# First head group of a two-graph attention kernel: scores from 32-row parts of q and k, warming matmuls, another order of loads

### What is the reference?

```python
# graph attention (12 heads of 32), then residual and layernorm
q, k, v = (split_heads(x @ W + b) for W, b in ((Wq, bq), (Wk, bk), (Wv, bv)))
scores = einsum('bhqd,bhkd->bhqk', q, k) / sqrt(32) + beta * adj
scores = where(adj > 0, scores, -9e15)
probs = softmax(scores, axis=-1)
x = layernorm(x + merge_heads(probs @ v))
# two layers of a second graph network (not touched by the change)
...
```

### What does the change do?

- Group 0 has no stacks. Its scores multiply 32 rows (one head) of q's parts with 32 rows of k's parts, in three passes, four heads per query tile: 12 matmuls of 32x128 by 32x512 into four banks (three score banks and ps_o).
- q_first and k_first, four buffers of their own, hold the parts of group 0. The copies into the stacks are gone, and the third place of k's stack of group 1 is filled by DMA and no longer by ScalarE.
- Matmuls of the identity (14 at the start, then 3, 1, 0, 3) go to ps_o ahead of and between the first projections.
- The small loads (bq, bk, beta) are issued by ScalarE; the adjacency of graph 0 comes in tiles 0, 1, and 2 to 3, and Wv's load no longer stands behind the stacks.
- The splits of the rest of Wq and Wk and of Wv, the projections and the v tiles of group 0 have other places. The first half of the v products of group 0 moves from tile 14 to tile 16. The first bias takes two VectorE steps instead of three.

```diff
-    PE_Q = {1: (0, 1, 2), 2: (9, 10, 11), 3: (at(1, 3), at(1, 5), at(1, 7))}
+    PE_Q = {1: (0, 1, 2), 2: (11, 12, 13), 3: (at(1, 3), at(1, 5), at(1, 7))}
-    PE_K = {1: (2, 3, 4), 2: (11, 12, 13)} | ...
-    HI_Q = {1: 3, 2: 12, 3: at(1, 8), 4: at(2, 6), 5: at(3, 6)}
-    HI_K = {1: 5, 2: 14, 3: at(1, 12), 4: at(2, 12), 5: at(3, 14)}
+    PE_K = {1: (3, 4, 5), 2: (12, 13, 14)} | ...
+    HI_Q = {1: 3, 2: 14, 3: at(1, 8), 4: at(2, 6), 5: at(3, 6)}
+    HI_K = {1: 6, 2: at(1, 0), 3: at(1, 12), 4: at(2, 12), 5: at(3, 14)}
-    PE_V0 = ((5, 5, 6), (6, 7, 7), (8, 8, 9), (9, 9, 10))
-    DVE_V0 = (7, 8, 10, 11)
-    W_V = (1, 2)
-    PE_PV = (14, 6)
+    PE_V0 = ((5, 5, 6), (7, 7, 8), (8, 9, 9), (9, 10, 10))
+    DVE_V0 = (7, 9, 10, 11)
+    W_K, W_V = 2, (4, 4)
+    WARM = (14, 3, 1, 0, 3)
+    PE_PV, FIRST_PV = (14, 6), at(1, 0)
...
+    def score_bank(T):
+        if T < SUBS:
+            return ps_o if T % HG == HG - 1 else ps_s[T % HG]
+        return ps_s[T % 3]
...
                 for ready, s in ((hi, 0), (lo, 1)):
-                    if G == 1 and stacked is k_stacked and s == 1:
-                        continue
                     sp.wait_ge(ready, G + 1)
...
-        for dst, src in ((bq_col, bq), (bk_col, bk)):
-            sp.dma_start(dst[:, :], src).then_inc(loads, 16)
-        sp.dma_start(beta_neg[:, :], beta.partition_broadcast(P)).then_inc(loads, 16)
-        load_adj(0, slice(0, 2), adj_first)
+        load_adj(0, slice(0, 1), adj_first[0])
         load_columns(stage1, Wq, slice(P, D), wq_staged[1])
+        load_adj(0, slice(1, 2), adj_first[1])
         load_columns(wk_stage, Wk, slice(P, D), wk_staged[1])
-        sp.wait_ge(q_hi, 1)
-        for place in (0, 2):
-            for j in range(HG):
-                sp.dma_start(q_stack[0][place * HD:(place + 1) * HD, j, :].bitcast(F32),
-                             q_part[0][j * HD:(j + 1) * HD, :].bitcast(F32)).then_inc(q_stacked, 16)
         load_columns(wv_stage, Wv, slice(0, D), wv_staged)
+        load_adj(0, slice(2, NT), adj_loaded[0])
         sp.dma_start(bv_row[:, :], bv.partition_broadcast(P)).then_inc(bv_loaded, 16)
-        load_adj(0, slice(2, NT), adj_loaded[0])
...
+        def first_scores(n):
+            wait(pe, masked, n * HG)
+            for n_pass, (s, t) in enumerate(((0, 0), (1, 0), (0, 1))):
+                if n == 0:
+                    pe.wait_ge((k_hi, q_lo, k_lo)[n_pass], 1)
+                for j in range(HG):
+                    rows = slice(j * HD, (j + 1) * HD)
+                    last = nc.tensor.matmul(score_bank(j)[:, :], q_first[s][rows, n * P:(n + 1) * P], k_first[t][rows, :],
+                                            start=(n_pass == 0), stop=(n_pass == 2))
+                    if n_pass == 2:
+                        last.then_inc(s_done, 1)
+
+        def keep_warm(times):
+            for _ in range(times):
+                nc.tensor.matmul(ps_o[:, 0:P], ident[:, :], ident[:, :], start=True, stop=True)
...
+                if T == FIRST_PV and h == 0:
+                    for m in range(NT):
+                        times_v(0, 0, m)
+                if t == tile and G >= h and T != PE_PV[0]:
...
+        pe.wait_ge(ident_ready, 2)
+        keep_warm(WARM[0])
         for w, hi, lo, to, done in ((w_q, wq_hi, wq_lo, ps_w[0], q_done), (w_k, wk_hi, wk_lo, ps_w[1], k_done)):
...
+        keep_warm(WARM[4])
...
         first_hi(w_q, stage1, slice(0, P), SCALE, wq_staged[0], wq_hi)
-        for c in range(DC):
+        split_x(0, 0)
+        for dst, src in ((bq_col, bq), (bk_col, bk)):
+            act.dma_start(dst[:, :], src).then_inc(loads, 16)
+        act.dma_start(beta_neg[:, :], beta.partition_broadcast(P)).then_inc(loads, 16)
+        for c in range(1, DC):
             split_x(0, c)
         first_hi(w_k, wk_stage, slice(0, P), 1.0, wk_staged[0], wk_hi)
         act.wait_ge(consts, 3)
-        part_hi(0, ps_w[0], q_done, bq_col, q_part, q_stacked, q_hi)
+        part_hi(0, ps_w[0], q_done, bq_col, q_first, q_stacked, q_hi)
+        part_hi(0, ps_w[1], k_done, bk_col, k_first, k_stacked, k_hi)
         first_hi(w_q, stage1, slice(P, D), SCALE, wq_staged[1], wq_rest_hi)
-        part_hi(0, ps_w[1], k_done, bk_col, k_part, k_stacked, k_hi)
-        place(0, k_part[0], k_hi, k_stack[0], 0)
-        place(0, k_part[1], k_lo, k_stack[0], 2)
-        first_hi(w_k, wk_stage, slice(P, D), 1.0, wk_staged[1], wk_rest_hi)
...
+        part_lo(0, ps_w[0], q_hi, bq_col, q_first, q_stacked, q_lo)
         first_bias(0)
-        part_lo(0, ps_w[0], q_hi, bq_col, q_part, q_stacked, q_lo)
-        place(q_part[1], q_lo, q_stack[0], 1)
-        part_lo(0, ps_w[1], k_hi, bk_col, k_part, k_stacked, k_lo)
-        place(k_part[0], k_hi, k_stack[0], 1)
-        first_lo(w_q, stage1, slice(P, D), SCALE, wq_rest_hi, wq_rest_lo)
+        part_lo(0, ps_w[1], k_hi, bk_col, k_first, k_stacked, k_lo)
         for T in range(TILES):
             G, t = divmod(T, SUBS)
             mask(T)
             if T == 0:
+                first_lo(w_q, stage1, slice(P, D), SCALE, wq_rest_hi, wq_rest_lo)
+            if T == 2:
                 first_bias(1)
```

More of the change, by code:

```diff
@@ L143, in build @@
     up_names = [[(f"up{u}_{t}", [P, N - t * P]) for t in range(NT)] for u in range(NB)]
-    (qs0, ks0), (aT0, *up0), (e_part_last,) = over(
-        [("q_stack0", stack_shape, F32R), ("k_stack0", stack_shape, F32R)],
+    part_names = [(f"{side}_{part}_first", [P, N], F32R) for side in ("q", "k") for part in ("hi", "lo")]
+    first_parts, (qs0, ks0), (aT0, *up0), (e_part_last,) = over(
+        part_names, [("q_stack0", stack_shape, F32R), ("k_stack0", stack_shape, F32R)],
         [("aT0", [P, NT, N])] + up_names[0], [("e_part_last", [P, 2, NT, N], F32R)])
@@ L161, in build @@
     q_part, k_part = (q_hi_part, q_lo_part), (k_hi_part, k_lo_part)
+    q_first, k_first = first_parts[0:2], first_parts[2:4]
     bias, v_sb = (bias0, bias1), (v0, v1)
@@ L181, in build @@
     xT_loaded, xn_loaded = [sem(f"xT_loaded{c}") for c in range(DC)], sem("xn_loaded")
-    adj_first, adj_loaded = sem("adj_first"), [sem(f"adj_loaded{u}") for u in range(NB)]
+    adj_first, adj_loaded = [sem(f"adj_first{n}") for n in range(2)], [sem(f"adj_loaded{u}") for u in range(NB)]
     a_loaded = [sem(f"a_loaded{u}") for u in range(NB)]
@@ L195, in build @@
     q_hi, q_lo, k_hi, k_lo, v_out = sem("q_hi"), sem("q_lo"), sem("k_hi"), sem("k_lo"), sem("v_out")
-    placed_act, placed_dve = sem("placed_act"), sem("placed_dve")
     q_stacked, k_stacked = sem("q_stacked"), sem("k_stacked")
@@ L227, in at @@
         return group * SUBS + t
-    ACT_PLACE = 10
-    PE_Q = {1: (0, 1, 2), 2: (9, 10, 11), 3: (at(1, 3), at(1, 5), at(1, 7))}
+    PE_Q = {1: (0, 1, 2), 2: (11, 12, 13), 3: (at(1, 3), at(1, 5), at(1, 7))}
     PE_Q |= {G: tuple(at(G - 2, t) for t in (0, 1, 2)) for G in (4, 5)}
-    PE_K = {1: (2, 3, 4), 2: (11, 12, 13)} | {G: tuple(at(G - 2, t) for t in ((8, 9, 10) if G < 5 else (11, 12, 13))) for G in (3, 4, 5)}
-    HI_Q = {1: 3, 2: 12, 3: at(1, 8), 4: at(2, 6), 5: at(3, 6)}
-    LO_Q = {1: 3, 2: 13, 3: at(1, 9), 4: at(2, 7), 5: at(3, 7)}
-    HI_K = {1: 5, 2: 14, 3: at(1, 12), 4: at(2, 12), 5: at(3, 14)}
-    LO_K = {1: 5, 2: 15, 3: at(1, 13), 4: at(2, 13), 5: at(3, 15)}
-    PE_V = (tuple(at(1, t) for t in (1, 2, 3)), tuple(at(2, t) for t in (1, 2, 3)),
+    PE_K = {1: (3, 4, 5), 2: (12, 13, 14)} | {G: tuple(at(G - 2, t) for t in ((8, 9, 10) if G < 5 else (11, 12, 13))) for G in (3, 4, 5)}
+    HI_Q = {1: 3, 2: 14, 3: at(1, 8), 4: at(2, 6), 5: at(3, 6)}
+    LO_Q = {1: 3, 2: 15, 3: at(1, 9), 4: at(2, 7), 5: at(3, 7)}
+    HI_K = {1: 6, 2: at(1, 0), 3: at(1, 12), 4: at(2, 12), 5: at(3, 14)}
+    LO_K = {1: 6, 2: at(1, 1), 3: at(1, 13), 4: at(2, 13), 5: at(3, 15)}
+    PE_V = (tuple(at(1, t) for t in (2, 3, 4)), tuple(at(2, t) for t in (1, 2, 3)),
             (at(2, 15), at(3, 0), at(3, 1)), tuple(at(3, t) for t in (5, 6, 7)))
     DVE_V = (at(1, 5), at(2, 5), at(3, 3), at(3, 9))
-    PE_V0 = ((5, 5, 6), (6, 7, 7), (8, 8, 9), (9, 9, 10))
-    DVE_V0 = (7, 8, 10, 11)
-    W_V = (1, 2)
-    PE_PV = (14, 6)
+    PE_V0 = ((5, 5, 6), (7, 7, 8), (8, 9, 9), (9, 10, 10))
[3 more added lines that the diff above has]
+    PE_PV, FIRST_PV = (14, 6), at(1, 0)
     DVE_INVERT, ACT_O = 3, 8
@@ L256, in build, with stacked_upto @@
     ACT_WEIGHTS = (at(3, 10), at(3, 12), at(5, 2))
[L258 to L265, removed]
+    def stacked_upto(G):
+        return max(G, 0) * STACK_DMAS
+    def score_bank(T):
+        if T < SUBS:
+            return ps_o if T % HG == HG - 1 else ps_s[T % HG]
+        return ps_s[T % 3]
     def group_graph(G):
@@ L294, in v_bank @@
     def v_bank(u, n):
-        return (ps_o, ps_w[0], ps_w[1], ps_o)[n] if u == 0 else ps_w[1]
+        return ps_w[n % 2] if u == 0 else ps_w[1]
     def slot_vals(k):
@@ L439, in project_qk @@
             for h in range(DC):
-                if G == 0 and part == 0:
+                if G == 0 and part == 0 and w is w_q:
```

(60 more changed lines are left out.)

### What did one profiled run look like?

The page is one execution under the profiler, slowest core; times in us unless marked ns, Lnnn a source line. Parts: engine busy times, 40 slices in busy tenths (PEclk is TensorE's granted clock), DMA queues, the critical chain, the costliest instruction groups (busy, mean ns, idle before and its releaser), DMA issues.

```text
span 335.4 us, 5649 instructions; the slowest of 8 cores (333.2 to 335.4 us)
## 1 busy us (share of the span) xinstructions
PE 300.9 (90%) x1940; PEld 252.0 (75%) x1940; DVE 243.6 (73%) x575; ACT 188.7 (56%) x392; POOL 126.8 (38%) x132
## 2 busy tenths in 40 slices
PE   1769999999999888999999999999899999999940
PEld 0558867887778546678689879998699987989840
DVE  2699677978978787777639953588555784599696
ACT  3578987979878867787641543137311363033531
POOL 2027447960001810053041368634251051554555
PEclk9979999999999959999999999999999999999995
DMA  6664775694433277000029200200000000000022
GB/s 141 188 136 117 160 186 130 162 285 110 105 78 86 54 151 246 0 4 1 2 83 189 98 2 0 70 2 1 0 2 0 2 1 0 2 0 1 2 94 94
DMA packets 18140, 25.02 MB, mean 75 GB/s; under 512 B 3392, under 2 KB 11072, under 8 KB 18112
## 3 DMA queue, kind: packets, MB, share of 16 engines
q1 hardware_dynamic: 18112, 24.66, 28.9%
HBM read 14.95 MB, written 1.57 MB: 49 GB/s over the span
## 4 chain that ended last, share of the span: by engine, by line
PE 61%; DVE 17%; ACT 7%; issue 6%; DMA 4%; POOL 2%; SPq 2%; POOLq 0%; DVEq 0%; ACTq 0%
PE bank L475 12%; PE bank L627 11%; PE bank L696 7%; PE bank L491 7%; PE bank L442 6%; PE bank L652 6%; PE bank L468 5%; PE bank L678 4%; PE bank L449 3%; DVE e_row L1110 3%; DMA x_raw<-in_xT 2%; ACT e_row L834 2%; DMA y<-in_Wv 2%; DVE sm L1004 2%; SPq L388 1%
## 5 line engine op out<-in xcount | busy, mean ns | idle before, releaser
L789 ACT ACTIVATE sm<-sm,least 128x512 f32<-128x512 f32 x96 | 69.5, 724 | 13.6 <-DVE least L1004 12.6
L1004 DVE CUSTOM_DVE_ANT_0 sm<-bank,bias 128x512 f32<-128x512 f32 x96 | 65.2, 684 | 11.2 <-PE bank L468 10.3
L475 PE MATMUL bank<-ident,sm 128*128 128x128 f32 x384 | 59.3, 278 | 4.3 <-DVE pT L1013 4.0
L475 PEld LDWEIGHTS bank<-ident,sm 128*128 128x128 f32 x384 | 46.3, 142 | 20.6 <-issue 8.5
L468 PE MATMUL bank<-k_stack,q_stack 96*128 96x512 f32 x96 | 42.4, 442 | 4.8 <-DMA q_stack<-q_hi_part 4.8
L1013 DVE COPY pT<-bank 128x512 f32<-128x512 f32 x48 | 33.0, 687 | 13.8 <-PE bank L475 13.8
L442 PE MATMUL bank<-xs,weights 128*128 128x512 f32 x108 | 35.5, 449 | 7.4 <-ACT xs L766 7.4
L797 ACT COPY pT<-bank 128x512 f32<-128x512 f32 x48 | 27.7, 578 | 14.0 <-PE bank L475 13.7
L627 PE MATMUL bank<-xs,weights 128*128 128x512 f32 x108 | 29.9, 409 | 1.9 <-DVE m_left L1081 1.4
L1406 POOL TENSOR_TENSOR e_part<-e_row,e_part 128x512 fp32r<-128x512 f32 x12 | 17.0, 1417 | 37.6 <-ACT e_part L839 37.6
L1370 POOL TENSOR_TENSOR weights<-x_raw,weights 128x1152 fp32r<-128x1152 f32 x3 | 8.0, 2682 | 58.3 <-ACT weights L807 58.3
(11 more groups left out here) (143 smaller groups left out, 587.6 us busy)
## 6 DMA issues: line engine op xcount, KB each, us to landing
q_stack<-q_hi_part SPq DMA_DIRECT2D x48, 64.0 KB, 2.0
k_stack<-k_hi_part SPq DMA_DIRECT2D x40, 64.0 KB, 2.1
aT<-in_adjT SPq DMA_DIRECT2D x2, 1024.0 KB, 7.7
x_raw<-in_xT SPq DMA_DIRECT2D x6, 256.0 KB, 4.8
y<-in_x SPq DMA_DIRECT2D x2, 768.0 KB, 8.4
q_stack<-q_lo_part SPq DMA_DIRECT2D x20, 64.0 KB, 2.4
bias<-in_adj SPq DMA_DIRECT2D x2, 512.0 KB, 7.8
bias<-in_adj SPq DMA_DIRECT2D x1, 1024.0 KB, 10.0
```

The lines of the kernel that those rows point to most:

```text
L475: last = nc.tensor.transpose(ps_t[T % 2][:, m * P:(m + 1) * P], sm[:, T % RING, m * P:(m + 1) * P], ident[:, :])
L789: nc.scalar.activation(tile, tile, ACT.Exp, bias=least[:, T % RING:T % RING + 1], scale=-1.0, accum_out=sums[G % 2][:, n, j:j + 1]).then_i ...
L1004: nc.vector.tensor_tensor_reduce(out=sm[:, T % RING, :], in0=ps_s[T % 3][:, :], in1=bias[u][:, t // HG, :], scale=1.0, scalar=BIG, op0=ALU ...
```

### How fast was the old version?

| what | before |
|---|---|
| time, median of 3 runs | 337.16 us (336.66 to 353.8) |
| the profiled execution: its time, its span | 337.15 us, 335.4 us |
| granted TensorE clock of the cores, mean | 0.970 to 0.979 |
| TensorE matmul busy | 300.9 us (90%) |
| VectorE, ScalarE, GpSimd busy | 243.6, 188.7, 126.8 us |
| TensorE in the chain that ended last | 61% |
| DMA of 64 KB into a stack, issue to landing, median | 2.0 to 2.4 us |

### Did it help?

Change in run time: +1.4%.

| | before | after |
|---|---|---|
| time, median | 337.29 us (4 runs) | 341.41 us (4 runs, 340.40 to 343.21) |
| the profiled execution: its time, its span | 337.15 us, 335.4 us | 341.49 us, 339.7 us |
| spans of the eight cores | 333.2 to 335.4 us | 333.8 to 339.7 us |
| TensorE, VectorE, ScalarE busy | 300.9, 243.6, 188.7 us | 307.9, 238.0, 180.2 us |

The ratio is 1.0137, with a 95% interval of 1.0097 to 1.0176: slower by 1.4%, where 1.3% faster was forecast. Medians here are over all executions of a kernel; the ratios leave out disturbed ones, most of them 351 to 367 us long. The cores also drifted apart: the fastest is nearly where it was, the slowest 4.3 us later.

The account below looks back on a forecast made before the run. Bound by a serial start (q and k projections, then stack copies): 3.3 us from stacks removed, 1.2 warming, 1 clock, less 0.5 for loads and bursts, gave 5.0; less 0.5 given back, 4.5 won: 332.7 us, range 329.5 to 336.8.

Parts of the forecast that it names:

- the three small loads issued by ScalarE, and the score bursts ..., cost about 0.5 us: Start of group 0: ScalarE issuing three small loads and score bursts waiting for four masks at once cost about 0.5 us.
- time won here should reach the end: After the serial start TensorE is nearly full, so time won at the start should shorten the whole kernel.
- Warming, 1.2 us: First projections, 8 to 12 us: eight matmuls at 0.45 us, read as twice the warm need; 1.2 us allowed as gain.
- The clock, 1 us: From 20 to 24 us only 0.59 of the clock is granted; busier work before may save 1 us more.
- First scores done by 16.8 us: Without group 0's stacks the first score ends its last pass near 16.8 us instead of 20.15: about 3.3 us won.
- Given back, 0.5 us for k's stack of group 1: Twelve transfers instead of eight land near 42 us, first score possible at 40.3; some 0.5 us of wait may survive.
- The rival, 32-row matmuls that don't overlap (about 340 us): Group 0's scores: 48 matmuls take 10.6 us where sixteen stack products took 3.5; no separate chance given.
- the 4.5 us forecast: Whole kernel: net gain of 4.5 us, 5.0 us won by group 0 less 0.5 us given back.

### Why was the prediction wrong?

The kernel became 1.4% slower; 1.3% faster was forecast, and 341.4 us lies outside the range of 329.5 to 336.8 us.

**The main cause.** The change hands the three small loads (bq, bk, beta) to ScalarE, which issues them after its first split of x, beta at 6.7 us in the mean of the cores instead of 4.2, behind 1.9 MB of weights and adjacency that SyncE issues from 3.2 us on. beta is used at 15.3 us instead of 10.7, and the first step of the scores, the high part of q (q_hi), starts at 15.5 us instead of 12.3, although the projection it reads is done earlier than before. With only these loads put back on SyncE's queue, q_hi started at 10.8 us and the kernel took 338.05 us instead of 341.41, 3.4 of the 4.1 us that the change had cost. With the DMAs for the stacks of group 3 issued early in both (below), issuing the small loads on ScalarE or on SyncE made the difference between 340.39 and 334.78 us, 5.6 us.

**The step that failed: "the three small loads issued by ScalarE, and the score bursts ..., cost about 0.5 us".** That fits the issuing alone: with ScalarE issuing them, the first projections ended 0.6 us later (13.3 instead of 12.7 us in the mean). It left out when beta lands. The loads cost 3.4 us of the time and 4.7 us at q_hi. The profile before had the warning: 0.5 KB took 6.7 us from issue to use even when issued early, and q_hi stood behind it in ScalarE's program with only 1.5 us to spare (beta used at 10.9, q_hi at 12.4 us). With so little slack, an issue 2.4 us later could not be free.

The Trainium skill, "DMA: Bandwidth & Descriptors", section "Issuing engines are not separate DMA queues", says that DMAs issued by the scalar, sync or gpsimd engine run on the same 16 DMA engines and interleave. The runs agree: with SyncE's big loads held back, beta, still issued by ScalarE, was used 1.7 us earlier.

**A second step failed: "time won here should reach the end".** The start sets when the later transfers are needed, and the time is that of the slowest core. SyncE's stacks of group 3 stand behind 2.7 MB of loads, whose issue led the first score of group 2 by 10.2 us before and by 7.4 us after the change. Some cores then wait 3 us for q's stack (until 84.24 us on core 0, 3.36 us of idle ScalarE), and such a core is often the last to end. With the small loads back on SyncE, the cores were on average about 3 us ahead of before at the first score of group 2, and the kernel still took 338.05 us. With the stacks of group 3 issued ahead of those loads as well it took 334.78 us; that move alone, in the kernel after, brought 340.39. What shortened the lead was not varied on its own. With the small loads back the 2.7 MB went out at 58.7 us, when they did before (58.9), for scores that came 3 us earlier. Candidates are four transfers more in the stacks of group 1, and q_hi of group 2, which went from tile 12 to tile 14 of group 0 and stood behind ScalarE's wait for k's projection (1.93 us in the kernel after): with the three splits of the second graph's x, which brought that wait, moved later, the lead was 8.7 us.

**Warming, 1.2 us: right for the start, and not in the time.** With the small loads on SyncE, the kernel without warming matmuls reached the first score of group 1 1.6 us later than with them, and its cores took 1.4 us longer on average, but the time was no longer (337.15 against 338.05 us, intervals overlapping). The forecast read it from eight matmuls of 0.45 us in a window whose granted clock is 1.00; that the pace could be better is borne out all the same (16 projection matmuls in 3.92 us with warming, 17 in 6.90 us without, one core of each). In the kernel after, warming could do nothing: the projections were not what q_hi waited for.

**The clock, 1 us: wrong.** In the kernel after the clock did not rise: TensorE was idle for 2.50 us ahead of the first scores and 1.21 us between their passes, and then the granted clock was 0.68 from 16 to 20 us and 0.50 (1.2 GHz) from 20 to 24 us; twelve matmuls of the next projections took 5.16 us in the chain. With the small loads early the gaps shrank and the clock was 1.00 (2.4 GHz) in both windows, and still nothing was won by it: from the end of the first query tile's scores to the first score of group 1 it took 26.2 us in the one and 26.3 in the other, in the mean of the cores. What sets the length of that stretch was not looked for.

**First scores done by 16.8 us: right as a mechanism.** They were done at 19.75 us with beta late, and at 15.4 us with beta early (slowest core of each).

**Given back, 0.5 us for k's stack of group 1: the wrong item, and too little.** The stack cost nothing: it was issued by 41.7 us, and its reader came at 46.0. But the lead shrank in places that had not been looked at. With beta early, the first scores ended 5.45 us earlier than before (14.81 against 20.26 us in the mean of the cores), and the first score of group 2 came 2.95 us earlier (66.17 against 69.12): 2.5 us were lost between. One part is ScalarE's 1.93 us wait for a projection that the change had moved one tile; moving the splits of the second graph's x that came with it took 0.8 us off the first four tiles of group 1 (8.6 to 7.8 us). Where the other 1.7 us went stays open. The products with v, 1.94 us, moved from before the first score of group 1 to behind it, and that accounts for no loss in the whole.

**The rival, 32-row matmuls that don't overlap (about 340 us): wrong, though near the measured time.** In the timeline of the kernel after, the passes of four start 0.23 us apart; a single stack product took as long (its start at 61.27 us, the next matmul's at 61.50):

```profile
25.17 0.40 PE L471 MATMUL bank<-k_hi_first,q_lo_first 32*128 32x512 f32 x4
...
25.40 0.40 PE L471 MATMUL bank<-k_lo_first,q_hi_first 32*128 32x512 f32 x4
...
61.27 0.39 PE L460 MATMUL bank<-k_stack,q_stack 96*128 96x512 f32 x1
61.50 0.60 PE L484 MATMUL bank<-ident,sm 128*128 128x128 f32 x4
```

The Trainium skill, "TensorEngine Tiling (Array Packing)", section "Key Properties", says that different tiles can run their matmuls in parallel; these rows agree. A time near a rival's does not confirm the rival.

**What the idea was worth.** With the small loads and the stacks of group 3 both early the kernel took 334.78 us, 0.9899 of before (0.9872 to 0.9925): 3.4 us by the ratio and 3.0 by the medians of that series (337.74 before), of the 4.5 us forecast.

### What carries over to other kernels?

Before a small load is moved to another engine or a later place, find its reader in the chain and write down how long before its use it was issued and how much slack it has; its size says little, since beta's 0.5 KB took 7 to 10 us among large transfers. A faster start moves every later transfer: check how far ahead of their readers the next large transfers are issued, and which small ones stand behind them on the same queue. When the time is that of the slowest of several cores, compare stretches core by core: here cores 3 us ahead on average, at 66 us, gave an unchanged time. And a faster clock counts only where the stretch gets shorter with TensorE.

### What did the runs show of the hardware that had not been expected?

- Passes of four 32-row matmuls with 512 columns went at 0.23 us for each pass, the pace of one 96-row matmul with 512 columns.
- The late small load differed much between cores, in the same program: beta was used at 13.2 to 16.9 us (issued at 5.7 to 7.7 us), and at 9.9 to 11.3 us when it was issued at 4.2 us. The cores' spans lay 2.2 us apart before and 5.9 us after. That was not the late load alone: with the load still late and the stacks of group 3 issued early they lay 2.1 us apart (profiled executions).
- The granted clock was 0.59 from 20 to 24 us in the kernel before (TensorE idle for 4.85 us ahead of the first score) and 0.68 and then 0.50 in the kernel after (idle for 2.50 and 1.21 us). It stayed at 1.00 from 8 to 24 us on all eight cores with the small loads early, with warming matmuls (idle for 0.40 us ahead of the last pass on the slowest core) and without any. The stretch from the first scores to group 1 took 26.2 to 26.3 us on every core of both the kernel after and the one with the loads early, whatever the clock.
- The first projections ran at two paces with the clock shown as 1.00 both times: 16 matmuls in 3.92 us with warming matmuls ahead of them, 17 in 6.90 us without (the small loads early in both, one core of each). The granted clock of the records did not show that difference.
- 64 KB transfers into q's stack, issued behind 2.7 MB of loads on SyncE's queue, took a median of 6.8 us (before) and 7.8 us (after) to land; with the loads issued behind them, 2.0 us.
